# Four fused layers on one core: bulk loads spread over the attention's units, key work two tiles ahead of the experts, expert rows read back inside their block

**Profiler page.** The page is one execution under the profiler, slowest core; times in us unless marked ns, Lnnn a source line. Parts: engine busy times, 40 slices in busy tenths (PEclk is TensorE's granted clock), DMA queues, the critical chain, the costliest instruction groups (busy, mean ns, idle before and its releaser), DMA issues. The chain is left out here.

```text
span 908.6 us, 16748 instructions
## 1 busy us (share of the span) xinstructions
PE 741.1 (82%) x5227; PEld 618.1 (68%) x5227; DVE 412.8 (45%) x1198; ACT 316.8 (35%) x838; POOL 400.7 (44%) x529
## 2 busy tenths in 40 slices
PE   5869999986879999778873617979889788988993
PEld 3447666653759999676642616979778677977892
DVE  2567777764427554477736471212222222322231
ACT  4336666665043333235634002322222322322230
POOL 4233333322045543524654033556466555555553
PEclk9989999998589999989965557989889999999997
DMA  5776555647948997044424062554332522335210
GB/s 146 199 143 117 115 122 122 124 125 232 349 117 272 373 356 237 20 105 70 65 41 164 24 207 85 161 152 147 109 104 65 153 56 80 111 109 161 60 39 17
DMA packets 150243, 123.95 MB, mean 136 GB/s; under 512 B 52492, under 2 KB 138629, under 8 KB 150170
## 3 DMA queue, kind: packets, MB, share of 16 engines
q1 hardware_dynamic: 138650, 102.68, 40.8%
q0 software_dynamic: 11520, 20.37, 7.5%
HBM read 163.24 MB, written 31.60 MB: 214 GB/s over the span
## 5 line engine op out<-in xcount | busy, mean ns | idle before, releaser
L968 PE MATMUL e_HP<-e_rT,w_up 128*128 128x128 f32 x1248 | 161.8, 293 | 28.5 <-DVE e_rT L1013 28.5
L968 PEld LDWEIGHTS e_HP<-e_rT,w_up 128*128 128x128 f32 x1248 | 159.8, 209 | 36.0 <-DVE e_rT L1013 34.4
L1001 ACT ACTIVATE e_hT<-e_HP,e_col 128x128 f32<-128x128 f32 x312 | 88.8, 368 | 245.5 <-PE e_HP L968 144.7
L980 PE MATMUL e_Y<-w_down,e_hT 128*128 128x256 f32 x624 | 147.2, 384 | 10.8 <-issue 10.5
L980 PEld LDWEIGHTS e_Y<-w_down,e_hT 128*128 128x128 f32 x624 | 116.6, 192 | 28.4 <-issue 14.6
L1013 DVE TENSOR_SCALAR e_rT<-e_T,e_col 128x128 f32<-128x128 f32 x78 | 28.4, 406 | 183.3 <-remote 98.4
L424 DVE TENSOR_REDUCE a_nm<-S 128x2 f32<-128x512 f32 x128 | 83.5, 684 | 41.6 <-PE S L491 41.3
L1077 POOL DMA_INDIRECT firsts<-e_yo,d_table x39 | 40.0, 1026 | 104.9 <-DVE e_yo L1026 97.9
L328 ACT ACTIVATE a_pexp<-S 128x1024 f32<-128x1024 f32 x64 | 64.7, 1016 | 31.6 <-PE S L509 31.2
L786 PEld LDWEIGHTS e_HP<-e_rT,w_up 128*128 128x128 f32 x512 | 59.5, 192 | 3.1 <-DVE e_rT L839 1.6
L786 PE MATMUL e_HP<-e_rT,w_up 128*128 128x128 f32 x512 | 60.0, 275 | 1.9 <-DVE e_rT L839 1.4
(11 more groups left out here) (329 smaller groups left out, 1294.0 us busy)
## 6 DMA issues: line engine op xcount, KB each, us to landing
w_up<-L_ffn_w_in SPq DMA_DIRECT2D x39, 1024.0 KB
w_down<-L_ffn_w_in SPq DMA_DIRECT2D x39, 1024.0 KB
w_up<-L_ffn_W_in SPq DMA_DIRECT2D x16, 1024.0 KB
w_down<-L_ffn_W_in SPq DMA_DIRECT2D x16, 1024.0 KB, 8.3
e_b2b<-L_ffn_b_in SPq DMA_DIRECT2D x55, 128.0 KB
scr<-a_parts SPq DMA_DIRECT2D x51, 128.0 KB
a_q<-scr SPq DMA_DIRECT2D x17, 192.0 KB
a_k<-scr SPq DMA_DIRECT2D x17, 192.0 KB
```

Source lines behind the costliest of these rows:

```text
L968: i = e.matmul(HP[r][:, j, :], w1[:, n % WR, k, P * j:P * j + P], rT[:, r, k, :], start=(k == 0), stop=(k == 1))
L980: i = e.matmul(Y[r][:, 0:D], hT[:, r, j, :], w2[:, n % WR, j, :], start=(j == 0), stop=(j == NJ - 1))
L1001: i = e.activation(hT[:, r, j, :], HP[r][:, j, :], ACT.Gelu, bias=col[:, n % 4, j:j + 1])
```

**Timings so far.**

- median of three runs: 904.84 us
- profiled execution, its own time: 910.65 us
- profiled execution, span: 908.6 us
- TensorE busy: 741.1 us, 82% of the span
- VectorE, ScalarE, GpSimd busy: 412.8, 316.8, 400.7 us
- first attention: 0 to 214.5 us
- switch routing: 214.5 to 254 us
- switch experts: 254 to 387.6 us
- linear attention begins: 387.6 us

**Task.**

```python
x = x + tanh(g_xattn[0]) * window_attention(layernorm(x), ctx, ctx)      # 8 x 256 x 256, 16 heads
x = x + tanh(g_ffn[0])   * switch_ffn(layernorm(x), Wg, W1, W2, ...)     # 16 experts, at most 128 rows each
x = x + tanh(g_xattn[1]) * linear_attention(layernorm(x), ctx, ctx, ...) # keys, values: layernorm(ctx @ wk), layernorm(ctx @ wv)
x = x + tanh(g_ffn[1])   * top2_ffn(layernorm(x), router, w1, w2, ...)   # 8 experts, 2 for each row
```

**Change tried.** It moves the loads of x and ctx from the start of step 0 to the ends of steps -1, 0 and 1; regroups ctx; moves one key tile from the expert block to the attention's end; lets the routing's key tiles start without waiting for the copy of the staged values; splits the key copy in the routing around the list scaling; begins the normalising of keys two tiles ahead; puts the reads of y0 at the end of the expert block's SyncE program, into the place of two weight tiles; and in the last layer runs the down product of the last but one tile ahead of the last tile's up product.

```diff
+CTX_GROUPS = ((0, 2), (2, 4), (4, 8), (8, 10), (10, 16))
-PROJECT_AT = {-2: (0, 2), -1: (2, 7), 0: (7, 9), 1: (9, 10)}
-IN_START, IN_FIRST, IN_ROUTING, IN_GAP = 10, 11, 13, 14
+PROJECT_AT = {-2: (0, 2), -1: (2, 6), 0: (6, 8), 1: (8, 10)}
+IN_START, IN_FIRST, IN_ROUTING, IN_GAP = 10, 12, 14, 15
...
# attention, SyncE
+            load(ctx_sb, ctx_in, 3, s_cx, CTX_GROUPS)
             def step(n):
-                if n.reg is None and n.c == 0:
-                    load(ctx_sb, ctx_in, 3, s_cx)
-                    for i in range(2, len(GROUPS)):
-                        load(x_sb, x, i, s_x)
-                    load(ctx_sb, ctx_in, 4, s_cx)
...
+                if n.reg is None and -1 <= n.c <= 1:
+                    load(x_sb, x, n.c + 3, s_x)
+                if n.reg is None and n.c == 1:
+                    load(ctx_sb, ctx_in, 4, s_cx, CTX_GROUPS)
# attention, GpSimd
-                if n.reg is None and n.c == 1:
-                    for i in range(2, len(GROUPS)):
+                if n.reg is None and n.c in (1, 2):
+                    for i in (2,) if n.c == 1 else (3, 4):
                         e.wait_ge(s_cx[i], 16)
# switch experts, SyncE, behind the last tile
+                if side is not None:
+                    e.wait_ge(s_h, 2 * tiles)
+                    for r in range(YR):
+                        e.wait_ge(s_st[r], landed(tiles - 1 - (tiles - 1 - r) % YR, YR))
+                    side.load_rows(e)
# switch experts, ScalarE, VectorE, GpSimd
-                        side.scalar(e, n)
+                    if side is not None and n + LEAD < NT:
+                        side.scalar(e, n + LEAD)
...
+                if side is not None:
+                    side.vector_head(e)
                 evac(0)
...
+                    if side is not None:
+                        side.pool(e, n)
                     if n >= 1:
                         store(n - 1)
-                    if side is not None:
-                        side.pool(e, n)
# last layer, TensorE
+                    if n == tiles - 1:
+                        down(n - 1)
                     if n < tiles:
                         up(n)
...
-                    if n >= 1:
+                    if n >= 1 and n != tiles - 1:
                         down(n - 1)
# switch routing, ScalarE
-                    lin.keep_scalar(e, IN_ROUTING, IN_GAP, turned, products, lin.value)
+                    lin.keep_turned(e, copy, IN_ROUTING, turned)
                     e.wait_ge(s_io, 4)
                     e.wait_ge(s_rt, 1)
                     list_scaled(e, rhs, part, None, s_sd)
+                    lin.keep_product(e, copy, IN_ROUTING, products, lin.value)
# switch routing, VectorE
-                    e.wait_ge(lin.s_kc, 2)
                     lin.keep_vector(e, IN_FIRST, IN_ROUTING, turned, products, lin.value)
# keys and values
+    def load_rows(self, e):
+        for g in range(NT // 2):
+            e.dma_start(self.y0[:, 2 * g:2 * g + 2, :], self.K["y0"].rearrange("(t p) d -> p t d", p=P)[:, 2 * g:2 * g + 2, :]
+                        ).then_inc(self.s_y0[g], 16)
+    def scalar_head(self, e, turned, product):
...
+        for t in range(LEAD):
+            self.scalar(e, t)
+    def vector_head(self, e):
+        e.wait_ge(self.s_w, self.n_w)
+        e.wait_ge(self.s_kc, 2)
+        for n in range(-LEAD, 0):
+            self.vector(e, n, None)
+            if n > -LEAD:
+                self.finish(e, n + LEAD - 1)
+LEAD = 2
# linear attention, SyncE
-                for g in range(NT // 2):
-                    e.dma_start(y0[:, 2 * g:2 * g + 2, :], K["y0"].rearrange("(t p) d -> p t d", p=P)[:, 2 * g:2 * g + 2, :]
-                                ).then_inc(s_y0[g], 16)
```

More of the change, by code:

```diff
@@ L132, in attention @@
         s_x = [sem(f"s_x{i}") for i in range(len(GROUPS))]
-        s_cx = [sem(f"s_cx{i}") for i in range(len(GROUPS))]
+        s_cx = [sem(f"s_cx{i}") for i in range(len(CTX_GROUPS))]
         s_g, s_tg = sem("s_g"), sem("s_tg")
@@ L153, in _, with load @@
         def _(e):
-            def load(dst, src, i, s):
-                t0, t1 = GROUPS[i]
+            def load(dst, src, i, s, groups=GROUPS):
+                t0, t1 = groups[i]
                 e.dma_start(dst[:, t0:t1, :], src.rearrange("b (c p) d -> p (b c) d", p=P)[:, t0:t1, :]).then_inc(s[i], 16)
             load(x_sb, x, 0, s_x)
-            load(ctx_sb, ctx_in, 0, s_cx)
+            load(ctx_sb, ctx_in, 0, s_cx, CTX_GROUPS)
             e.dma_start(gates[:, 0:2], g_x.rearrange("(a n) -> a n", a=1).to_broadcast([P, 2])).then_inc(s_g, 16)
             e.dma_start(gates[:, 4:6], g_f.rearrange("(a n) -> a n", a=1).to_broadcast([P, 2])).then_inc(s_g, 16)
-            load(ctx_sb, ctx_in, 1, s_cx)
+            load(ctx_sb, ctx_in, 1, s_cx, CTX_GROUPS)
             lin.load_kv(e)
             load(x_sb, x, 1, s_x)
-            load(ctx_sb, ctx_in, 2, s_cx)
+            load(ctx_sb, ctx_in, 2, s_cx, CTX_GROUPS)
+            load(ctx_sb, ctx_in, 3, s_cx, CTX_GROUPS)
             def step(n):
-                if n.reg is None and n.c == 0:
-                    load(ctx_sb, ctx_in, 3, s_cx)
-                    for i in range(2, len(GROUPS)):
-                        load(x_sb, x, i, s_x)
-                    load(ctx_sb, ctx_in, 4, s_cx)
                 if n.reg is None and n.c == 2:
@@ L1262, in _ @@
                     e.activation(ex[:], ex[:], ACT.Exp).then_inc(s_ex, 1)
-                    lin.keep_scalar(e, IN_ROUTING, IN_GAP, turned, products, lin.value)
+                    copy = lambda o, i: e.activation(o, i, ACT.Copy)
+                    lin.keep_turned(e, copy, IN_ROUTING, turned)
                     e.wait_ge(s_io, 4)
@@ L1340, in __init__ @@
         self.s_wkv, self.s_w, self.n_w = sem("c_wkv"), sem("c_w"), 16 * 8
+        self.s_y0 = [sem(f"c_y0{i}") for i in range(NT // 2)]
         self.s_kt, self.s_ke, self.s_kp, self.s_kr, self.s_kc = (sem("kv_" + n) for n in ("kt", "ke", "kp", "kr", "kc"))
@@ L1349, in stage @@
         self.ctxT = flat[:, 0:4 * P].rearrange("p (r k t) -> p r k t", r=2, k=2)
-        self.staging = flat[:, 4 * P:4 * P + (IN_FIRST + 1) * VW].rearrange("p (t w) -> p t w", w=VW)
+        self.y0 = self.K["w1"][:, 0:2].rearrange("p n k f -> p (n k f)").rearrange("p (t d) -> p t d", d=D)
+        self.staging = flat[:, 4 * P:4 * P + IN_FIRST * VW].rearrange("p (t w) -> p t w", w=VW)
     def staged(self, t):
@@ L1355, in slot @@
     def slot(self, t):
-        return t if t < IN_START else t - 1 if t > IN_START else NT
+        return t if t < LAST_OWN else t - 1 if t > LAST_OWN else NT
     def value(self, t):
         return self.values[:, self.slot(t), 1:1 + D]
+    def load_rows(self, e):
+        for g in range(NT // 2):
+            e.dma_start(self.y0[:, 2 * g:2 * g + 2, :], self.K["y0"].rearrange("(t p) d -> p t d", p=P)[:, 2 * g:2 * g + 2, :]
+                        ).then_inc(self.s_y0[g], 16)
     def load_kv(self, e):
@@ L1394, in unstage @@
         e.memset(self.eps[:], EPS_LN).then_inc(self.s_kg, 1)
-        e.tensor_copy(self.values[:, 0:IN_START, 1:1 + D], self.staging[:, 0:IN_START, 1:1 + D]).then_inc(self.s_kc, 1)
-        e.tensor_copy(self.values[:, NT, 1:1 + D], self.staging[:, IN_START, 1:1 + D]).then_inc(self.s_kc, 1)
+        e.tensor_copy(self.values[:, 0:LAST_OWN, 1:1 + D], self.staging[:, 0:LAST_OWN, 1:1 + D]).then_inc(self.s_kc, 1)
+        e.tensor_copy(self.values[:, NT, 1:1 + D], self.staging[:, LAST_OWN, 1:1 + D]).then_inc(self.s_kc, 1)
     def turn(self, e, t, turned, arrived=None):
@@ L1401, in turn @@
         if arrived is not None:
-            for i, (t0, t1) in enumerate(GROUPS):
+            for i, (t0, t1) in enumerate(CTX_GROUPS):
                 if t0 <= t < t1:
@@ L1424, in project, with keep_turned, keep_product @@
             self.multiply(e, t, product)
-    def keep(self, e, copy, first, end, turned, product, value):
[L1428 to L1433, removed]
+    def keep_turned(self, e, copy, t, turned):
+        e.wait_ge(self.s_kt, t + 1)
+        wait(e, self.s_kp, t - 1)
+        copy(self.ctxT[:, t % 2].rearrange("p k t -> p (k t)"), turned[t % 2]).then_inc(self.s_ke, 1)
+    def keep_product(self, e, copy, t, product, value):
+        e.wait_ge(self.s_kp, t + 1)
+        copy(self.key[:, t, :], product[t % 2][:, 0:D])
+        copy(value(t), product[t % 2][:, D:2 * D]).then_inc(self.s_kr, 1)
+    def keep(self, e, copy, first, end, turned, product, value):
+        self.keep_turned(e, copy, first, turned)
         for t in range(first, end):
             if t + 1 < end:
[L1436 to L1439, removed]
+                self.keep_turned(e, copy, t + 1, turned)
+            self.keep_product(e, copy, t, product, value)
     def keep_scalar(self, e, first, end, turned, product, value):
@@ L1495, in measure @@
                 e.bn_aggr(self.mv[:, r, i, :], self.st[:, r, i, :]).then_inc(self.s_kb, 1)
[L1497 to L1520, removed]
+        if n < 0:
```

(35 more changed lines are left out.)

**Outcome.** The edit cost 1.1% of the run time.

The changed kernel took 911.48 us, the median of 21 runs, beside 904.07 us for the kernel before in as many. The ratio is 1.0106, with an interval of 1.0079 to 1.0132: slower by about 1%. The ratio leaves out executions more than 1.5% above the fastest of the same kernel, five of the 21 of before and none of the changed one, so it lies above the ratio of the two medians, 1.0082. The spans of the two profiled executions (908.6 and 908.9 us) don't show this, because the one of before came from an execution longer than its median. So the traces are compared by stretches, and the medians give the total.

What follows compares the result with a forecast made beforehand. Chains of waits were taken to bound the attention's start, routing and both block ends, TensorE the time between. Terms -1 (attention), -3.3 (routing), +0.5 and +3 (expert block), -1.3 (last layer) summed to -2.1 us: 902.7 us, range 897.5 to 907.

Steps and rivals of the forecast that it cites:

- The late context group: Attention's step 2: GpSimd waits for its landing, estimated near 56 us, so transposes at 57.00 us move little; 1 us gained.
- The slower side: GpSimd's context wait 5 us longer than thought and 3 us of loads fully exposed: about 908 us; chance of slower 0.11.
- The 5 us of the scratch reads: Attention's start: spreading bulk loads queued before the scratch store frees most of unit 2's wait until 50.16 us, about 5 us.
- Routing: VectorE loses its 3.46 us wait, earlier list scaling gives about 1 us, extra key tile returns 1.2 us: 3.3 us gained.
- The key work ahead of the first row copy: Expert block's head: costs about 1 us, half returned by one tile fewer there; counted as +0.5 us.
- The eight loads of expert rows: Expert block's end: 3.95 us of SyncE loads now precede the barrier, GpSimd's earlier store returns part; 3 us lost.
- The last layer's end: Down product comes 3.7 us sooner, but its store stands behind a gather at 888.70 us that does not move; 1.3 us gained.

**Why the prediction was wrong.**

The forecast was 902.7 us, 2.1 us below the kernel before; the changed kernel took 911.48 us.

The main cause of the slower time: in the attention's step 2 GpSimd waits for the context group of tiles 10 to 15 before it splits the maxima of unit 1, the largest scores of its rows, which TensorE then transposes. The change issues that group at the end of step 1, at 60.40 us. GpSimd stands for 15.86 us, until 66.89 us, and TensorE for 12.80 us behind it. By the transposes of unit 2's maxima (82.84 us, before 70.13 us) the changed kernel is 12.7 us late. With this wait alone moved into the loop, ahead of the group's first use, 7.4 us of that came back, and the ratio to the kernel before was 1.0032 in place of 1.0106. With the key tiles of the attention's steps put back as well, all of it came back (14.2 us, ratio 0.9942). With the group issued one step earlier, at 41.24 us, and GpSimd's wait left where it is, the ratio was 1.0011.

**The late context group.** The prediction saw that GpSimd would stand at the head of step 2 until this group had landed, and put the landing near 56 us, so that the transposes of unit 1's maxima, at 57.00 us before, "move little" and the attention gains 1 us. This is the step that failed: GpSimd went on at 66.89 us, and the attention lost 11.9 us by the traces, measured to the routing's start. The mechanism was right, the size of the wait was not, by 10.9 us. Two things account for the size. The scratch stores of unit 3, ahead of the group on SyncE, had their data at 44.06 us, but SyncE's program has the small load of unit 0's maxima in front of them, and ScalarE began to write those only at 49.64 us, behind the copies of the second key tile of step 1. With the key tiles alone put back the group went out 4.9 us earlier, at 55.54 us, GpSimd went on at 62.30 us, and TensorE's wait was 6.39 us. What was still missing then, 6.3 us, is as long as the transfer: in these two kernels the group took 6.4 and 6.6 us from issue to landing. So 56 us is near the time at which the group could be issued, not the time at which it could have landed.

The Trainium skill says in "DMA: Bandwidth & Descriptors", "Anatomy of one DMA — SWDGE (gpsimd) path", that DMA engines don't wait on semaphores; a wait is held by the sequencer that issues. The traces agree: stores ready at 44.06 us were issued at 50.95 us, behind another transfer's wait.

**The slower side was named, and too small.** The prediction gave the late wait as the strongest way to a slower end, 5 us longer than thought, together with the loads of expert rows at the end of the expert block: about 908 us. The wait ended 10.9 us later than thought, while those loads cost less than thought. The chance of 0.11 for slower was too low.

**The 5 us of the scratch reads.** Spreading the loads was to free about 5 us of TensorE's wait for unit 2's reads, though that wait itself was only 2.89 us. The reads were issued at 36.32 us in place of 42.28 us, but unit 2 started at 49.85 us, only 0.3 us earlier: TensorE had by then waited 4.36 us in step 1 for VectorE's first maxima of unit 1 and run a second key tile. And the next product, the second pass of unit 0, stood behind VectorE's filling of a_k (a memset behind its statistics) in both kernels and began at 52.56 us, before at 52.54 us. With the key tiles put back and GpSimd's wait in the loop, unit 2 started at 46.95 us, and TensorE waited 3.98 us for that filling, until 51.95 us. One wait gone uncovered the next.

**Routing.** VectorE was to lose its wait for GpSimd's copy of the staged values, and the lists were to be scaled earlier: 3.3 us were expected, after 1.2 us for the extra key tile at the attention's end. The attention's end grew by 1.2 us (17.6 to 18.8 us from its last transposes) and the routing shrank by 5.6 us. The wait of 3.46 us became 0.27 us. Net 4.4 us, better than forecast.

**The expert block.** The key work ahead of the first row copy cost 0.6 us, as forecast (0.5). The eight loads of expert rows in front of the barrier at its end were to cost 3 us; they cost 1.0 us, and the barrier of before had come 3.6 us after GpSimd's last instruction, the one after only 1.1 us behind SyncE's last load. What filled those 3.6 us isn't shown.

**The last layer's end.** 1.3 us were expected of the down product that runs earlier, 2.6 us measured. The last gather came 0.3 us after the last result, before 2.9 us. The gather before it, which the forecast took not to move, came 4.95 us after the third last result in place of 6.42 us.

Outside the attention's start these terms gained 1.1 us in the forecast and 4.6 us in the two traces (the routing's net 4.4, the expert block's +0.6, +0.8 and +1.0, the last layer's 2.6). With the attention part of the change taken back and the rest kept, the ratio to the kernel before was 0.9999 (0.9956 to 1.0042), so that a gain of this size is neither shown nor excluded. The attention part alone, on the kernel before, gave 1.011 (1.0019 to 1.0202): within these intervals it is the whole loss.

**What to carry to other kernels.**

When a load is moved later, find every wait for it, and the first use behind each wait: a wait placed for convenience ahead of unrelated work becomes a stall as soon as the load is late. Date the load by walking the issuing queue's program from the top, each wait in turn, not from when its own data are ready, and add the time from issue to landing, here 6.4 us for 768 KB. Two changes that look apart (a tile moved to another step, a load moved to another step) can meet on one in-order queue.

**What the runs showed of the hardware.**

A wait for a transfer of 12 KB cost TensorE nearly 5 us. With GpSimd's wait moved into the loop, ScalarE had written the maxima at 58.57 us; SyncE issued their load at 65.23 us, behind the loads of x, ctx and the weights, while the DMA queues moved 291 GB/s (61 to 69 us), and TensorE waited 4.91 us for it, until 4.64 us after the issue. In the kernel before it was issued at 59.29 us, 1.6 us after ScalarE's copy, and TensorE waited 0.40 us, until 3.22 us after the issue. So 6.7 us lay between the data and the issue in place of 1.6 us, and 4.64 us between the issue and TensorE's start in place of 3.22 us.

The bulk loads in front cost something of their own. With the key tiles put back as well, SyncE issued this load at 59.01 us, again 1.6 us after ScalarE's copy, but behind the loads of x and ctx (54.15 and 54.80 us). TensorE went on only 5.27 us after the issue and waited 2.44 us. Between 58 and 62 us the DMA queues moved 345 to 350 GB/s there, and 185 to 219 GB/s in the kernel before.

The Trainium skill says in "DMA: Bandwidth & Descriptors", "Queues, rings and completion order", that each DMA engine consumes the descriptors of a ring in order. The 5.27 us in place of 3.22 us agree with that; no run here separates the order from the shared bandwidth.

ScalarE's first square root in the expert block needed a table load. The timeline of the kernel after, 264 to 270 us:

```profile
265.14 1.28 ACT L1492 ACT_TABLE_LOAD   x1
...
266.44 0.48 ACT L1492 ACTIVATE kv_rs<-kv_mv,kv_eps 128x2 f32<-128x2 f32 x2
266.77 0.17 DVE L1534 RECIPROCAL kv_rs<-kv_rs 128x2 f32<-128x2 f32 x1 [3.93 <-ACT kv_rs L1492]
268.62 0.42 DVE L845 COPY e_rT<-e_T 128x256 f32<-128x256 f32 x1
```

The table load took 1.28 us and the function began 0.02 us behind it. In the change it lies on the way to the first row copy, where VectorE waits 3.93 us.
